# A new order and new slots for the projection chunks of a banded window attention

## The diff under test

The four chunks of a band are made in the order 2, 3, 0, 1. Both key chunks go into the first slot in which the ring allows the band, the query chunks into the next two slots, one each. The slots of the high and low copies, which differed from those of the projections for band 1, now are the same. The waits on tokens, high halves and the band's last chunk follow the new order. By slot, with (band, chunk), the old and the new lists are:

```diff
--- before.py
+++ after.py
@@ -153,18 +153,15 @@
 
 def projected():
 
-    slots = {0: [(1, 0), (1, 1)], 1: [(1, 2)], 2: [(1, 3)]}
-    for band in range(2, BANDS):
-        chunks = [(band, n) for n in range(NS)]
-        for t in range(last_step(band - 2) + band % 2, first_step(band)):
-            slots[t] = [chunks.pop(0)]
-        slots[first_step(band) - 1] += chunks
+    slots = {}
+    for band in range(1, BANDS):
+        first = last_step(band - 2) if band > 1 else 0
+        slots |= {first: [(band, n) for n in CHUNKS[0:2]], first + 1: [(band, CHUNKS[2])], first + 2: [(band, CHUNKS[3])]}
     return slots
 
 
+CHUNKS = [2, 3, 0, 1]
 PROJECTED = projected()
-
-COPIED = PROJECTED | {0: [(1, 0)], 1: [(1, 1)], 2: [(1, 2), (1, 3)]}
 RESULT_SLOT = {(last_step(band) + NS if band < BANDS - 1 else LAST_SLOT): band for band in range(BANDS)}
 
 
@@ -573,7 +570,7 @@
 
             def project(b, n, use):
 
-                if n == 0:
+                if n == CHUNKS[0]:
                     pe.wait_ge(u_staged[b % U_RING], (b // U_RING + 1) * 16)
                 pe.wait_ge(S["pj_copied"], use - 1)
                 if use == NS + 1:
@@ -591,7 +588,7 @@
                 for band in range(BANDS):
                     if t == first_step(band):
 
-                        pe.wait_ge(S["pj_copied"], USES[band, NS - 1] + 1 if band else NS)
+                        pe.wait_ge(S["pj_copied"], USES[band, CHUNKS[-1]] + 1 if band else NS)
                 if t == 1:
                     pe.wait_ge(S["pf_copied"], NS)
                 if t >= 1:
@@ -990,7 +987,7 @@
 
             def projection_low(b, n, use):
 
-                dve.wait_ge(S["pj_hi"], b * NS + n + 1)
+                dve.wait_ge(S["pj_hi"], b * NS + CHUNKS.index(n) + 1)
                 src = ps[:, projection_bank(use), 0:BW]
                 if n < 2:
                     for h in range(2):
@@ -1020,7 +1017,7 @@
                         first_low(1, n)
                 if 1 <= t <= ALL_STEPS:
                     invert(t - 1)
-                for band, n in COPIED.get(t, []):
+                for band, n in PROJECTED.get(t, []):
                     projection_low(band, n, USES[band, n])
                 if 3 <= t < ALL_STEPS + 3:
                     out_low(t - 3)
```

## The program it belongs to

```python
x = x + _L0_conv_ref(_gn(x), w_qkv, w_out, b_out, rel_h, rel_w)      # x: 8 x 32 x 32 x 256
x = x + _L1_conv_ref(_gn(x), ...)                                    # untouched by the change

def _L0_conv_ref(x, w_qkv, w_out, b_out, rel_h, rel_w):              # windows 8x8, stride 4: 7x7 of them
    qkv = jnp.einsum('bnwlc,oc->bnwlo', xv, w_qkv)
    q, kk, v = jnp.split(qkv, 3, axis=-1)                            # 8 heads of 32
    dots = jnp.einsum('bnwlhd,bnwmhd->bnwhlm', q, kk) * scale
    ...                                                              # relative bias, one per query row
    attn = jax.nn.softmax(dots, axis=-1)
    out = jnp.einsum('bnwhlm,bnwmhd->bnwlhd', attn, v).reshape(B, nH, nW, L, C)
    out = jnp.einsum('bnwlc,oc->bnwlo', out, w_out) + b_out
    ...                                                              # windows added back into the image
```

## Where the time went without the edit

| what | value |
| --- | --- |
| time, median of 3 runs | 363.41 us (362.53 to 364.05) |
| profiled execution | 364.37 us |
| its span, slowest core | 362.6 us |
| PE busy | 321.9 us, 89% |
| VectorE (DVE) busy | 271.7 us, 75% |
| ScalarE (ACT) busy | 263.4 us, 73% |
| GpSimd (POOL) busy | 236.3 us, 65% |
| chain that ended last | PE 39%, ACT 34%, DVE 20% |
| granted clocks of the cores | 0.983 to 0.995 |

### Profiler output for the unedited kernel

How to read it: one execution, slowest core, us unless ns; L and a number is a source line. 1 busy time by engine, 2 the same in 40 slices (tenths; PEclk the granted TensorE clock), 3 DMA queues, 4 the chain that set the end, 5 groups by cost and what they waited for, 6 DMA issues and landing times.

```text
span 362.6 us, 7357 instructions; the slowest of 8 cores (358.2 to 362.6 us)
## 1 busy us (share of the span) xinstructions
PE 321.9 (89%) x2615; PEld 187.2 (52%) x2615; DVE 271.7 (75%) x631; ACT 263.4 (73%) x777; POOL 236.3 (65%) x262
## 2 busy tenths in 40 slices
PE   4899898997999767889999998999899999997875
PEld 4895565665656545779333343534353435343434
DVE  2488867796877653574999878797889888988773
ACT  1058786767686654217846389999999999999992
POOL 6071777646653557205999806778787878787984
PEclk9999999999999999998999999999999999999999
DMA  5333020422203011103000000000000010000000
GB/s 141 121 62 88 4 45 3 85 37 48 48 10 56 3 31 31 31 0 87 2 0 23 0 2 23 3 22 16 22 16 22 15 24 14 22 17 23 14 4 29
DMA packets 9289, 11.26 MB, mean 31 GB/s; under 512 B 1562, under 2 KB 7332, under 8 KB 9252
## 3 DMA queue, kind: packets, MB, share of 16 engines
q1 hardware_dynamic: 8304, 10.24, 12.6%
q10 hardware_dynamic: 948, 0.55, 0.5%
HBM read 3.69 MB, written 1.06 MB: 13 GB/s over the span
## 4 chain that ended last, share of the span: by engine, by line
PE 39%; ACT 34%; DVE 20%; issue 3%; DMA 2%; SPq 1%; DVEq 0%
ACT junk L1315 13%; ACT z_ring L1327 8%; PE ps L766 6%; ACT big L1220 5%; PE ps L485 4%; PE ps L478 4%; PE ps L668 3%; PE ps L480 3%; PE ps L479 3%; DVE z_ring L1137 3%; DVE big L961 3%; DVE mx L960 3%; ACT big L1209 2%; DMA x_pix<-in_x 2%; PE ps L762 2%
## 5 line engine op out<-in xcount | busy, mean ns | idle before, releaser
L1469 POOL TENSOR_TENSOR acc<-z_ring,acc 128x512 f32<-128x512 f32 x69 | 87.9, 1274 | 23.2 <-ACT z_ring L1327 16.8
L1137 DVE SCALAR_TENSOR_TENSOR z_ring<-ps,ssq,rows_bc 128x256 f32<-128x256 f32 x208 | 86.3, 477 | 2.1 <-DVE ssq L1130 0.3
L1315 ACT ACTIVATE junk<-ps 128x256 f16<-128x256 f32 x208 | 80.8, 461 | 1.1 <-PE ps L824 0.9
L1327 ACT ACTIVATE z_ring<-z_ring 128x1024 f32<-128x1024 f32 x51 | 58.5, 1153 | 0.0
L1315 ACT ACTIVATION_READ_ACCUMULATOR junk<-ps 128x1 f32 x208 | 56.7, 285 | 0.0
L1408 POOL TENSOR_TENSOR big<-big,rz 128x512 f32<-128x512 f32 (+1 forms) x25 | 25.7, 1027 | 42.1 <-DVE rz L975 42.1
L821 PE MATMUL ps<-big,ot 128*128 128x512 f16 x104 | 39.5, 380 | 7.3 <-DVE z_ring L1137 7.3
L1459 POOL TENSOR_TENSOR z_ring<-w_taps,feat 128x512 f32<-128x512 f32 x20 | 27.1, 1376 | 19.7 <-ACT feat L1254 19.7
L822 PE MATMUL ps<-big,ot 128*128 128x512 f16 x104 | 39.4, 379 | 0.0
L969 DVE TENSOR_TENSOR big<-ps,big 128x256 f16<-128x256 f32 (+1 forms) x25 | 10.5, 419 | 31.2 <-ACT big L1226 31.2
L1220 ACT ACTIVATE big<-ps 64x512 f32<-64x512 f32 x49 | 28.7, 586 | 2.3 <-PE ps L638 2.0
(11 more groups left out here) (202 smaller groups left out, 808.7 us busy)
## 6 DMA issues: line engine op xcount, KB each, us to landing
z_ring<-z_ring SPq DMA_DIRECT2D x6, 256.0 KB, 4.0
ot_mix<-ot SPq DMA_DIRECT2D x16, 96.0 KB, 2.1
res_even<-z_ring SPq DMA_DIRECT2D x4, 256.0 KB, 4.0
out<-out_sb SPq DMA_DIRECT2D x8, 128.0 KB, 2.1
feat<-in_w_qkv SPq DMA_DIRECT2D x1, 768.0 KB, 8.9
w_taps<-taps_apart SPq DMA_DIRECT2D x12, 64.0 KB, 3.3
res_odd<-z_ring SPq DMA_DIRECT2D x3, 256.0 KB, 4.2
x_pix<-in_x ACTq DMA_DIRECT2D x4, 128.0 KB, 4.5
```

Source lines behind the costliest of these rows:

```text
L1137: last = V.scalar_tensor_tensor(z_ring[:, slot, u, at], ps[:, pair_bank(2 * p + u), at], ssq[:, slot, 2, n:n + 1], rows_bc[:, 0, :], ALU.m ...
L1315: last = A(junk[:, g % 4 * 2 + o, :], ps[:, pair_bank(g), o * C:(o + 1) * C], ACT.Square, accum_out=ssq[:, g // 2 % ZR, 0, n:n + 1])
L1327: A(z, z, ACT.Prelu, alpha=NEG_SLOPE).then_inc(S["l_ready"], 1)
L1469: G.tensor_tensor(acc[:, u, :], *terms, ALU.add).then_inc(S["l_added"], 1)
```

## Measured

Run time went up by 1.1%.

The changed kernel takes 367.5 us (median of 6 runs, 366.31 to 368.12), the kernel before 363.24 us beside it (6 runs). The ratio is 1.0114, with a 95% interval of 1.0097 to 1.0132: about 4.1 us slower. In some executions of a kernel, whichever it is, the cores of a die get a lower clock and the time is longer; the ratios leave these out, while the times given beside them are medians of all executions.

A forecast was written before the change was run, and what follows sets the result against it. A VectorE and ScalarE loop sets plain slots, TensorE bands' first scores and output-projection slots. 0.6 + 0.6 - 0.45 + 1.65 - 0.45 - 0.1 = 1.85 us slower, taken as 1.6: 365.0 us, range 363.3 to 366.6.

The forecast's parts named there:

- The clock: TensorE's work: a chunk put at about 1.15 us, with no term for a clock fall.
- Slot 17: Output projection with two chunks, waiting for the first key chunk's bank: 0.1 us gained on balance.
- Slots 1 and 3: Query chunk made in slot 1 on VectorE, second chunk on ScalarE in slot 3: 0.6 us lost each.
- Slots 9 to 11: In slot 10 the output projection waits for VectorE to free the key chunk's bank: about 1.65 us later.
- Slots 7 and 14: Bands' first scores wait less for the last chunk: about 0.45 us gained each.
- The discount: Sum of 1.85 us slower cut to 1.6 because some losses may overlap.
- The strongest case for the other side: VectorE early enough in slots 10 and 17, ScalarE slack in 1 and 3: only four 0.45 gains stay, 361.6 us.

The follow-up runs named there:

- the first filling: Changed kernel plus 16 spare TensorE matmuls ahead of slot 3's scores and 14 in slot 10's wait; 368.85 us, ratio 1.0137.

## Afterwards

### Why the prediction was wrong

The prediction said 365.0 us, 1.6 above the kernel before, in a range from 363.3 to 366.6; the changed kernel took 367.5 us, 1.0114 times the time before, about 4.1 us more. The main cause of the loss has two parts. The first is that the attention pipeline becomes 2.8 us longer even at the full clock (106.2 to 109.0 us from the first to the last maximum). In slots 10 and 17 the output projection waits 1.95 and 0.78 us for a PSUM bank that VectorE frees late, which costs 1.67 us over slots 9 to 11 and 0.49 over slots 16 and 17. Slots 0 to 3 lose 1.47 us to copies that no longer fit beside the rest, and slots 7 and 14 gain 0.83. The second part is the clock: the idle time of 1.95 us in slot 10, and one of 2.24 us ahead of slot 3's scores that costs nothing by itself, bring TensorE's clock down for another 1.7 us on seven of eight cores. With the bands that cause all this (1, 2, 4 and 6) laid out otherwise and bands 3 and 5 left as changed, the pipeline took 105.2 us on all cores and the kernel 361.93 us against 362.67.

- **The clock, the step that failed most.** The sum priced every matmul at the full clock and had no term for a fall of the clock. In the changed kernel a wait of 1.95 us in slot 10 is followed by a granted clock of 0.50, 1.2 GHz, and the output projection takes 4.11 us on core 4, against 2.43 us on core 2, whose clock stayed up after the same wait. Spare matmuls placed inside the two waits kept the clock at 2.4 GHz in both slots on all cores and brought the ratio from 1.0114 to 1.0066, 1.7 us. The Trainium skill says on its page "TensorE: Matmul & The Clock Gate", section "What's actually happening", that "the default state is throttled, and activity releases the throttle", with 1.2 and 2.4 GHz as the two levels. The trace agrees: the granted clock is 1.00 ahead of the wait in slot 10 of core 4, 0.50 in the windows after it, and 1.00 again from 79 us on.
- **Slot 17, a term with the wrong sign.** The prediction gave slot 17 a gain of 0.1 us. The output projection had begun 1.91 us after the slot's maximum (core 4 before) and now begins 2.54 us after it (core 2), when VectorE has freed the bank; slot 17 grew by 0.62 us, slot 16 gave back 0.13, and the two lost 0.49 us. It was the same mechanism as in slot 10, and the prediction names it for slot 17 too. Of what it says stands ahead of the key chunk (maximum, subtraction, inverse), one thing is missing: a row operation of 0.40 us ahead of slot 17's maximum (L945 after the change, `rows_of_step`), which stands where the reciprocal of 1.74 us stands for slot 10. Left out, it would account for 0.4 of the 0.6 us by which the term was off; that it was left out isn't shown, as the prediction doesn't give the working.
- **Slots 1 and 3, right in kind and a little short.** A query chunk made in the slot in which it is copied, and a second chunk in slot 3, were put at 0.6 us each. They cost 0.72 (slots 0 and 1) and 0.75 us. With bands 1 and 2 put back alone the four slots returned to their old lengths to 0.01 us. What the prediction didn't see is that the same reordering left TensorE idle for 2.2 us ahead of slot 3's scores (0.5 before); the time from slot 2's maximum to slot 3's stayed at 3.60 us, so the idle time costs nothing itself, but the clock falls after it on three cores.
- **Slots 9 to 11, right.** The output projection now waits for the bank of the first key chunk, behind VectorE's reciprocal. Forecast 1.65 us, measured 1.67. With the reciprocal cut to 16 columns and TensorE's work unchanged, slots 9 to 11 took 15.07 us instead of 16.56, the clock fall of slot 10 was gone too, and the kernel took 364.88 us, 1.0050 times the kernel before. With one query chunk instead of the two key chunks in slots 10 and 17 the same slots took 14.52 us.
- **Slots 7 and 14, right.** Forecast 0.45 us of gain each, measured 0.42 and 0.41.
- **The discount.** The terms summed to 1.85 us, and 0.25 was taken off because losses might overlap. They didn't: the changes of the slots add up to 2.80 us. Putting bands 1 and 2 back, and moving the key chunks of bands 4 and 6, added up too, to 105.2 us as summed beforehand.

At the full clock the pipeline lost 2.8 us instead of 1.6: 0.6 of the 1.2 us between them is slot 17, about 0.3 slots 0 to 3, and 0.25 the discount. The clock adds 1.7. That is more than the 2.5 us by which the forecast was off, and it may be so because three cores of the kernel before have a fall too, of 0.8 us in slot 21.

The strongest case for the other side that the prediction named, 361.6 us if only the four gains stayed, was not what happened, since the bank waits came. The kernel that came nearest to it was the one with bands 1, 2, 4 and 6 laid out so that no such wait arises: 0.9976 of the time before.

What stays open: why the clock falls on some cores in slot 3, on others in slot 10 and on one in neither, though each of the two waits is the same on all cores to 0.01 us. In the profiled execution each of the seven cores pays once in these two slots, and nothing in the runs shows what decides where.

### What to carry to other kernels

When a producer on TensorE takes turns on banks, ask for every slot which copy frees the bank and what stands ahead of that copy in the other engine's fixed order, odd setup work included; two uses of one bank pair ahead of a third in the same slot make a wait out of a free bank. Idle time on TensorE that a sum shows as free may not be: put a wait of 2 us down with the price of a clock fall besides, here 1.7 us, and look at every core, since the slowest one sets the time. Fill such a wait with spare matmuls only up to its length: at half the number they saved 1.7 us, at the full number the falls were gone as well, but the spare work overran the waits and the kernel was no faster than without them (368.85 us, ratio 1.0137 against 1.0114).

### What the runs showed of the hardware that was not expected

- A wait of 1.95 or 2.24 us on TensorE was followed by 1.2 GHz on seven of eight cores, once each in these two slots, and cost 1.6 to 1.7 us of the chain.
- A row of shorter waits may do it too, though no run tested this. In the changed kernel cores 0 and 5 fall in slot 21, behind these waits on core 0, and lose 0.6 us; cores 1 and 4 have the same three waits and no fall:

```profile
121.09 0.63 PE L635 MATMUL ps<-ident,big 128*128 128x128 f32 x4 [0.55 <-ACT big L1217]
123.73 0.53 PE L603 MATMUL ps<-big 64*128 64x64 f16 x24 [1.43 <-DVE big L958]
125.47 0.79 PE L635 MATMUL ps<-ident,big 128*128 128x128 f32 x4 [0.46 <-ACT big L1217]
```

- The kernel before has a fall behind one longer wait, in slot 21, on three cores. TensorE's row on core 1 of the kernel before, with the wait ahead of band 6's first scores:

```profile
120.17 0.56 PE L606 MATMUL ps<-big 64*128 64x64 f16 x24 [1.93 <-DVE big L1002]
```

  The same wait of 1.92 to 1.93 us stands there on all eight cores. Slot 21 takes 5.35 to 5.39 us on the three (cores 1, 3 and 5) and 4.54 on the others. The trace of before thus held a price for it, 0.8 us, on cores other than the slowest, at which the prediction did not look. (Core 2 is the slowest of that profile because its pipeline began at 30.26 us, the others' at 26.96 to 28.04, and not by a longer pipeline.) The Trainium skill has, on its page "TensorE: Matmul & The Clock Gate", in the section "A second HAM failure mode: psum-queue depth-cycling", a kernel whose TensorE idles a little between groups of matmuls as it cycles through PSUM banks, with the clock going down and up. This trace agrees as far as the short waits go: with 0.55, 1.43 and 0.46 us of idle time between groups the clock of cores 0 and 5 went down to 0.50 and up again in slot 21. The 1.93 us are a wait for VectorE's copy of a key chunk and not for a bank.
- An fp32 matmul of 128 by 128 on the identity took 0.23 to 0.24 us in the filled waits (3.74 us for 16, 3.39 for 14). The chain of before had 36 pieces of this kind in 4.02 us, 0.11 each, but each matmul is two such pieces in the trace (16 calls show as x32), which is where the overrun of the first filling came from.
